# Attention block with a quantised feed-forward on one core: the order of work inside GpSimd's slot

## What was changed

The order of GpSimd's work in slot p changes. Before it is: mask sums of pair p+1, powers and hidden rows, residual rows, odd head of pair p, low halves. After it is: powers and hidden rows, odd head of pair p, mask sums of pair p+2, residual rows, low halves. The sums of two pairs, no longer one, are computed before the first slot. The next mask is converted in slot 6, no longer in slot 7. The residual rows are added in slots 5 and 6, no longer in 6 and 7, and each of the two waits for the output row that used its buffer last, where one wait for both rows stood. No instruction is added or dropped apart from waits.

```diff
@@ base_rows(b, t)
                 if t == 0:
                     pool.wait_ge(xres_in, 16 * b)
-                    if not (isinstance(b, int) and b < 2):
-
-                        pool.wait_ge(out_ready, TT * (b - 1))
-                    else:
-                        pool.wait_ge(b2_half, 1)
+                if not (isinstance(b, int) and b < 2):
+
+                    pool.wait_ge(out_ready, TT * (b - 2) + t + 1)
+                else:
+                    pool.wait_ge(b2_half, 1)
@@ batch(b), before the first slot (AHEAD = 2)
-                    bias_scores(0, 0)
+                    for p in range(AHEAD):
+                        bias_scores(0, p)
@@ batch(b), slot p
                 for p in range(PAIRS):
-                    if attends(b):
-                        if p < PAIRS - 1:
-                            bias_scores(b, p + 1)
-                        elif inside(b, 0, B - 2):
-                            convert_mask(b + 1)
-                            bias_scores(b + 1, 0)
                     if inside(b, 0, B - 2) and p == 0:
                         x_power(b)
+                    for kind, j, c, _ in jobs_b(b, p - 1):
+                        if kind == "F1":
+                            y_low(j, c)
                     if inside(b, 1, B):
...
-                        if p >= PAIRS - TT:
-                            base_rows(b, p - PAIRS + TT)
-                    for kind, j, c, _ in jobs_b(b, p - 1):
-                        if kind == "F1":
-                            y_low(j, c)
                     if attends(b) and not (isinstance(b, int) and b == 0):
                         normalise_odd(b, p)
+                    if attends(b):
+                        if p < PAIRS - AHEAD:
+                            bias_scores(b, p + AHEAD)
+                        elif inside(b, 0, B - 2):
+                            if p == PAIRS - AHEAD:
+                                convert_mask(b + 1)
+                            bias_scores(b + 1, p + AHEAD - PAIRS)
+                    if inside(b, 1, B) and p in (5, 6):
+                        base_rows(b, p - 5)
```

More of the change, by code:

```diff
@@ L49 @@
 RING = 8
+AHEAD = 2
 STEADY = [
```

## The program it belongs to

```python
xn = layernorm(x, g_in)
q = heads(xn @ Wq) * DH ** -0.5; k, v = split(xn @ Wkv)     # a null key and value stand in front
sim = q @ k.T + bias                                        # bias (16, 256, 256), null column in front
sim = where(causal or padding mask, -big, sim)
attn = softmax(sim)
out = layernorm((attn @ v) @ Wo, g_out)
h = layernorm(out) * ln_gamma + ln_beta
y = silu(h @ w1 + b1)                                       # w1, w2 dequantised, 256 x 1024 and 1024 x 256
return x + out + 0.5 * (y @ w2 + b2)
```

## Baseline

| | |
|---|---|
| median of three runs | 433.3 us |
| the profiled execution | 433.66 us, span 431.9 us |
| TensorE busy | 392.9 us (91%) |
| GpSimd busy | 333.4 us (77%) |
| VectorE busy | 305.2 us (71%) |
| ScalarE busy | 287.2 us (66%) |
| GpSimd, mask sums | 120.6 us, 128 instructions, 963 ns each |
| GpSimd, odd heads | 91.6 us in the group of 128 columns, 828 ns each |
| chain that ended last | TensorE 58%, GpSimd 16%, VectorE 12% of the span |
| granted TensorE clock | 0.964 on average, 1.00 from 105 to 375 us |

### Its profile

How to read it: one execution, slowest core, us unless ns; L and a number is a source line. 1 busy time by engine, 2 the same in 40 slices (tenths; PEclk the granted TensorE clock), 3 DMA queues, 4 the chain that set the end, 5 groups by cost and what they waited for, 6 DMA issues and landing times.

```text
span 431.9 us, 11215 instructions
## 1 busy us (share of the span) xinstructions
PE 392.9 (91%) x3500; PEld 351.0 (81%) x3500; DVE 305.2 (71%) x1052; ACT 287.2 (66%) x873; POOL 333.4 (77%) x401
## 2 busy tenths in 40 slices
PE   5686987979999999999899999999999999798995
PEld 5675876959789987989799987998798979677985
DVE  2578996666876788577876788487866786556554
ACT  3385797667784878477875878478856795467122
POOL 4269737688996899769987899779976999578243
PEclk9578998989999999999999999999999999969999
DMA  6482331000000100010100110010000010000000
GB/s 209 172 307 99 105 117 29 25 2 2 27 3 11 41 27 0 0 49 0 27 0 12 36 27 0 0 49 27 0 0 24 0 27 2 26 0 26 2 25 26
DMA packets 13036, 16.86 MB, mean 39 GB/s; under 512 B 2384, under 2 KB 11344, under 8 KB 12880
## 3 DMA queue, kind: packets, MB, share of 16 engines
q1 hardware_dynamic: 12432, 15.78, 11.2%
q10 hardware_dynamic: 576, 0.73, 0.5%
HBM read 14.41 MB, written 2.10 MB: 38 GB/s over the span
## 4 chain that ended last, share of the span: by engine, by line
PE 58%; POOL 16%; DVE 12%; issue 9%; ACT 2%; DMA 2%; DVEq 0%; POOLq 0%; SPq 0%; ACTq 0%
PE G_ps L1120 12%; PE G_ps L1122 10%; PE G_ps L1121 10%; PE O_ps L1251 8%; PE S_ps L1217 8%; PE T_ps L1232 7%; POOL score L528 5%; POOL score L489 4%; POOL y_l L519 3%; DVE score L943 2%; DMA scratch<-in_wq 2%; DVE pT L967 2%; POOL x_rs L493 1%; DVE o_l L973 1%; DVE x_st L916 1%
## 5 line engine op out<-in xcount | busy, mean ns | idle before, releaser
L657 ACT ACTIVATE score<-score,neg_max 128x129 f32<-128x129 f32 (+1 forms) x256 | 113.4, 446 | 18.1 <-DVE neg_max L943 17.1
L489 POOL TENSOR_TENSOR score<-maskrow,bias 128x386 f32<-128x386 f32 x128 | 120.6, 963 | 3.6 <-PE T_ps L1232 1.9
L528 POOL TENSOR_SCALAR score<-score,rdenom 128x128 f32<-128x128 f32 x112 | 91.6, 828 | 22.1 <-DVE rdenom L951 21.6
L943 DVE CUSTOM_DVE_ANT_0 score<-S_ps,score 128x129 f32<-128x129 f32 (+1 forms) x256 | 76.3, 353 | 39.8 <-PE S_ps L1217 21.0
L666 ACT ACTIVATE score<-score,rdenom 128x128 f32<-128x128 f32 (+1 forms) x128 | 51.1, 448 | 35.1 <-DVE rdenom L951 35.1
L1232 PE MATMUL T_ps<-ident,score 128*128 128x128 f32 x384 | 55.3, 282 | 17.6 <-POOL score L528 13.2
L1232 PEld LDWEIGHTS T_ps<-ident,score 128*128 128x128 f32 x384 | 43.8, 144 | 22.5 <-issue 21.4
L1251 PE MATMUL O_ps<-pT,v_live 128*64 128x256 f32 (+1 forms) x512 | 52.0, 348 | 0.0
L657 ACT ACTIVATION_READ_ACCUMULATOR score<-score,neg_max 128x1 f32 x256 | 48.2, 188 | 0.0
L1217 PE MATMUL S_ps<-k_h,q_h 64*128 64x130 f32 (+1 forms) x256 | 43.4, 335 | 5.2 <-DVE neg_max L943 3.0
L1251 PEld LDWEIGHTS O_ps<-pT,v_live 128*64 128x64 f32 x512 | 33.5, 144 | 16.2 <-issue 6.5
(11 more groups left out here) (113 smaller groups left out, 1147.0 us busy)
## 6 DMA issues: line engine op xcount, KB each, us to landing
xs<-in_x SPq DMA_DIRECT2D x8, 256.0 KB, 3.0
scratch<-in_q SPq DMA_DIRECT2D x4, 512.0 KB, 3.5
scratch<-in_s SPq DMA_DIRECT2D x4, 512.0 KB, 4.8
scratch<-in_x SPq DMA_DIRECT2D x8, 256.0 KB, 2.7
out_rows<-out_sb SPq DMA_DIRECT2D x16, 128.0 KB, 1.7
bias<-in_bias_rows SPq DMA_DIRECT2D x1, 1544.0 KB, 7.5
scratch<-in_wo SPq DMA_DIRECT2D x2, 512.0 KB, 3.6
bias<-in_bias_rows SPq DMA_DIRECT2D x1, 772.0 KB, 10.6
```

Source lines behind the costliest of these rows:

```text
L489: g.tensor_tensor(score[:, h % RING, :], maskrow[:, :], bias[:, h, :], ALU.subtract).then_inc(score_bias, 1)
L528: i = g.tensor_scalar(score[:, s, c:c + w], score[:, s, c:c + w], rdenom[:, s, qt:qt + 1], None, ALU.mult)
L657: a.activation(score[:, s, c:c + w], score[:, s, c:c + w], ACT.Exp, bias=neg_max[:, s, qt:qt + 1], scale=-1.0, accum_out=denom[:, s, qt:qt ...
L943: v.tensor_tensor_reduce(out=score[:, s, c:c + w], in0=S_ps[i][:, s0:s0 + w], in1=score[:, s, c:c + w], scale=1.0, scalar=3.0e38, op0=ALU. ...
```

## On the chip

New time over old: 1.0102, so slower.

The change made the kernel slower by 1.0%: 435.5 us median (434.92 to 439.64, 11 runs) against 432.6 us (430.65 to 434.16, 11 runs), a ratio of 1.0102 with a 95% interval of 1.007 to 1.0135. The profiled execution took 434.92 us, with a span of 433.1 us.

A forecast was written before the change was run, and what follows sets the result against it. The prediction took TensorE as nearly the bound where the change acts. About 5.5 us from odd-head waits and 0.5 us from batch 1 and the last batch gave 433.3 - 6 = 427.3 us, range 422.5 to 432.

The forecast's parts named there:

- the odd head moves ahead of the 1.84 us of sums everywhere: GpSimd's slots: odd head ahead of the mask sums, returning about 5.5 of TensorE's 7.9 us of middle-batch waits.
- a slot earlier than needed: GpSimd's mask sums, computed one slot before VectorE needs them, should end VectorE's 2.7 us wait per batch.
- VectorE's wait for the sums: Middle batches: VectorE waits 18.7 us, in 7 waits, for a pair's mask sums; 2.7 us per batch should vanish.
- The strongest way to the other side: Slot 6 carries 7.2 us against a mean 5.9; slot 7's odd head starts 1.3 us late, costing 9 us, near 436.
- a gain of 0.5 us: Batch 1 and the last batch, where GpSimd mostly waits for VectorE: 0.5 us expected back.
- TensorE is nearly the bound: Middle batches at full clock: TensorE busy 43.44 of 45 us, leaving at most about 9.4 us to gain.

## Review

### Why the prediction was wrong

The prediction was 427.3 us (422.5 to 432), faster by 6 us; the kernel became slower, 435.5 us against 432.6.

**The main cause: a drop of TensorE's clock in batch 0.** In the changed order, two instructions of GpSimd in the first two slots, the low halves of the output weights, come behind a pair of mask sums, no longer ahead of it. That shifts GpSimd against VectorE, which in batch 0 normalises the odd heads and dequantises the first-layer weights: the odd head and the dequantisation of slot 3 take 3.20 us, no longer 1.91. TensorE idles 2.2 us for the dequantised weights, and from about 2 us behind that gap the granted clock is at half (0.57 from 44 to 46 us, then 0.50). The matrix job on these weights, 32 products (the bias job), takes 5.34 us in place of 3.79. The stretch from the first transposes to those of batch 2 grows from 91.8 to 95.1 us. The kernel before loses clock in batch 0 too, behind a gap of 2.42 us about 6 us earlier, but for half as long (3.4 us against 6.8), and it reaches the bias job no earlier, 18.3 us behind the first transposes against 18.2. So the gap itself cost next to nothing and the longer stay at half clock nearly all. In one profile, that of the changed kernel with only the low halves of the hidden layer put back ahead of the sums, the clock stayed up behind the same 2.2 us gap, and the stretch took 92.1 us. With these two instructions moved alone the kernel before took 435.06 us against 431.14 (ratio 1.0098); with them alone put back, the changed kernel was at a ratio of 1.0028. With 16 idle transposes in TensorE's gap and nothing else, the changed kernel was at 1.0031 (1.0005 to 1.0057), although the dequantisation ended nearly as late: by these ratios about 0.7 of the 1.0 points are the clock. The mean granted clock over all executions says the same, 0.961 for the changed kernel, 0.972 with the 16 transposes and 0.971 for the kernel before.

**The second cause: the order inside the gap between two odd heads.** The middle batches take 47.51 us each, no longer 47.38, because the low half of the hidden layer now stands behind the sums, next to the odd head of slot 7. Between the odd heads of slots 6 and 7 in the profile it took 1.74 us there, and 1.28 us in its old place, while the residual row's second instruction went from 1.06 to 0.74 us. The time from the end of one odd head to the start of the next grew from 5.69 to 5.84 us. With the low halves of the hidden layer put back ahead of the sums, a batch was at 47.37 us. With the new order from batch 1 on alone the kernel was slower by 0.4% (0.1 to 0.8). The 0.13 us in six batches are 0.8 us of it, or 0.2%; the rest is within that interval and is not explained.

**The step that failed: "the odd head moves ahead of the 1.84 us of sums everywhere".** From this the prediction took that TensorE's transposes would wait 5.5 us less for the odd head. It does move ahead inside a slot, but a slot is no barrier. GpSimd's list is one sequence, and the change rotates it: it takes the sums of pair p+1 from the front of slot p and puts the same sums at the back of slot p-1. Between the odd heads of pairs p-1 and p stand, before and after, the sums of pair p+1, the mask at the same place, and the same residual row. So no odd head became ready earlier, and the waits of the transposes for it went from 7.9 to 8.6 us where 5.5 us were to come back. The sums "a slot earlier than needed" were no earlier either: the loop before already computed pair p+1's sums ahead of pair p's odd head, and nothing but the neighbours in between has changed places.

**VectorE's wait for the sums was misread.** The 18.7 us that VectorE, by the table of waits, waited in the middle batches for GpSimd's mask sums were to vanish; they stayed at 18.0 us. The profile of the kernel before has, in one such wait, first VectorE's row and then TensorE's scores of the same pair:

```profile
231.59 0.29 DVE L943 CUSTOM_DVE_ANT_0 score<-S_ps,score 128x129 f32<-128x129 f32 x1 [3.20 <-POOL score L489]
```

```profile
230.41 0.33 PE L1217 MATMUL S_ps<-k_h,q_h 64*128 64x130 f32 x2
...
231.08 0.28 PE L1217 MATMUL S_ps<-k_h,q_l 64*128 64x258 f32 x2
```

The instruction waits for scores and sums. The scores ended at about 231.4 us, 0.2 us ahead of it. The sums that ended at 231.46 us are a later pair's; the needed ones had ended at 224.6 us. The end of the sums in slot 7 at 203.5 us, which the prediction gave as an example, made no such wait at all: at 205.07 us VectorE had waited 0.34 us, for scores.

**The strongest way to the other side was priced on the same error.** The prediction's case for a time near 436 us gave GpSimd 7.2 us of work in slot 6 and the odd head of slot 7 a delay of 1.3 us per batch, 9 us in all. The measured 435.5 us is near it by luck. The work between the two odd heads is unchanged, and the delay was 0.15 us.

**Batches 0 and 1 were left out of the account.** The first two batches got no term for a loss: batch 1 and the last batch together were given a gain of 0.5 us, and batch 0 nothing. The change does touch batches 0 and 1, where GpSimd also splits weights, and that is where 3.2 us were lost.

What held: TensorE is nearly the bound in the middle batches, 43.3 to 43.4 us busy of 45, and no work was added or removed.

The Trainium skill, "SBUF — State Buffer", section "SBUF: two separate sides", says that VectorE and GpSimd share one pair of ports under an exclusive lock, taken also by a VectorE instruction with two inputs from SBUF against a GpSimd instruction that reads SBUF. The trace agrees in kind: both sides stretch when they meet, GpSimd's causal edit of the bias from 0.77 to 2.73 us and the dequantisation from 1.21 to 1.89. That it is this lock was not tested by itself.

### What to carry to other kernels

Before pricing a reordering in a loop, write out the engine's whole sequence over the loop's edge and compare what stands between two consecutive critical instructions; if the sets are the same, the change is a rotation, and only the neighbours inside the set can matter. A wait for two semaphores is believed only when the named producer's result is the one that is needed; look up the other one's end. Read the untypical first batches apart, for a 2 us gap ahead of dense matrix work can cost more through the clock than by its length, and a few idle transposes in it (here 16, 1.97 us, about 0.7% of the time back) are a cheap test. Look at the granted clock of the kernel before as well: here it had a drop of its own, and only the difference between the two counts.

### What the runs showed of the hardware

- **The gap and the clock.** A gap of 2.2 us on TensorE, ahead of the bias job, was followed by half clock in three of four profiles that had it (job 5.34, 5.39 and 4.56 us). In the fourth the granted clock stayed at 1.00 and the job took 3.76 us, with the same gap. A gap of 2.42 to 2.44 us a few microseconds earlier, in the kernel before and two others, was followed by half clock in two of three (16 value products in 2.50 and 2.44 us, and in 1.52 us in the third). The Trainium skill, "TensorE: Matmul & The Clock Gate", section "Part 1: The HAM clock gate", says that the clock follows how busy the array has been lately and that the same kernel can fare differently from run to run; both agree with these profiles.
- **The clock and the spread of the times.** In 28 executions of the kernel before, those with a mean granted clock of 0.975 or more took 428.5 to 430.5 us, and those with 0.964 or 0.965 took 432.8 to 434.5 us.
- **The clock before the first transposes.** It varies between executions too: it was at half from about 12.5 to 26 us in the profile of the kernel before and from about 17 to 24 us in that of the kernel after, and over the eight profiles 24.2 to 26.8 us pass until the first transposes. The two profiles alone would have shown a difference of 1.2 us in span, where the medians differ by 2.9 us.
- **Elementwise work next to other elementwise work.** The two instructions of an odd head on VectorE took between 0.70 and 1.88 us in one and the same kernel; GpSimd ran mask sums beside the long pair and mostly a causal edit beside the short one. These figures repeat from run to run: the kernel before and the one with the new order in the loop alone show 1.88 and 1.89 us for the long pair and 0.70 us for the short one.
